# Rounding the last feed-forward's input inside the cross attention before it, closing the experts on three engines, and film matmuls ahead of the convolutions

## The diff under test

- The last cross attention also works on the feed-forward's input. On DVE, after the copy of a tile's heads, one of four parts is done for the chunk that is complete: the inverse square root without ACT (16 small steps), normalization with the block peaks, the scales, the spread. POOL rounds the piece after a tile's bias, and DVE finishes it into `xq[c]`. This is done for chunks 0 to 2. The last chunk is done in parts within the feed-forward's loop; the feed-forward begins with the turn of `xq[0]`. ACT no longer takes a square root and no longer normalizes there.
- The experts are closed on three engines: PE adds x and the two replies by identity matmuls in PSUM, ACT copies the sum to x, DVE takes the statistics of it and writes the moments one chunk behind.
- In the mix all four `film_out` come before the convolutions.

```diff
@@ -1556,14 +1556,12 @@
                             last = pe.matmul(p_y[rows, d, :], toeplitz.matrix[rows, :, d], film.mod[rows, :, d], start=True, stop=True)
                     last.then_inc(conv_done, 1)
-                film_out(0)
-                film_out(1)
+                for c in range(NC):
+                    film_out(c)
                 for loaded in toeplitz.loaded:
                     pe.wait_ge(loaded, 16 * S // toeplitz.GROUPS)
                 for b in range(NC):
                     convolved(b)
-                    if b < 2:
-                        film_out(b + 2)
             @block.scalar
             def _(act):
...
@@ -2125,6 +2125,17 @@
                         down(j, e)
                     for n, room in enumerate((p_h[0], p_h[1], p_g[0])):
                         level3.turn(pe, n, room)
+                    pe.wait_ge(b_read, NC)
+                    pe.wait_ge(xT_ready, J)
+                    pe.wait_ge(y_ready, J)
+                    flat = lambda ap: ap.rearrange("p t d -> p (t d)")
+                    for c in range(NC):
+                        pe.matmul(p_new[c][:], core.ident[:], flat(core.x[:, c * TC:(c + 1) * TC, :]), start=True, stop=False)
+                    for c in range(NC):
+                        pe.wait_ge(replies_loaded[c], 32)
+                        for k in range(2):
+                            last = pe.matmul(p_new[c][:], core.ident[:], flat(replies[:, k, c * TC:(c + 1) * TC, :]), start=False, stop=(k == 1))
+                        last.then_inc(summed, 1)
                 @block.scalar
                 def _(act):
...
@@ -2143,6 +2154,9 @@
                         act.activation(g[j % 2], h[j % 2], ACT.Gelu).then_inc(g_ready, 1)
                     for n, room in enumerate((p_h[0], p_h[1], p_g[0])):
                         level3.keep(act, n, room)
+                    for c in range(NC):
+                        act.wait_ge(summed, c + 1)
+                        act.copy(core.x[:, c * TC:(c + 1) * TC, :].rearrange("p t d -> p (t d)"), p_new[c][:]).then_inc(x_kept, 1)
                 @block.vector
                 def _(dve):
...
@@ -2189,13 +2203,19 @@
                         dve.tensor_scalar(outbox[:, j, :], p_y[j % 2][:, 0:D], inbox[:, j, D + 1:D + 2], None, ALU.mult).then_inc(y_ready, 1)
                         if j % 2 and j // 2 < level3.PIECES:
                             level3.piece(dve, j // 2)
-                    dve.wait_ge(b_read, NC)
+                    def moments(c):
+                        dve.wait_ge(stats_ready, c + 1)
+                        for t in range(c * TC, (c + 1) * TC):
+                            dve.bn_aggr(core.mv[:, t, :], new_stats[:, t, :])
                     for c in range(NC):
-                        at = slice(c * TC, (c + 1) * TC)
-                        dve.wait_ge(replies_loaded[c], 32)
-                        dve.tensor_tensor(replies[:, 0, at, :], replies[:, 0, at, :], replies[:, 1, at, :], ALU.add).then_inc(summed, 1)
-                        dve.wait_ge(summed, c + 1)
-                        store(dve, c, lambda out: dve.tensor_tensor(out, core.x[:, at, :], replies[:, 0, at, :], ALU.add))
+                        dve.wait_ge(x_kept, c + 1)
+                        for t in range(c * TC, (c + 1) * TC):
+                            last = dve.bn_stats(new_stats[:, t, :], core.x[:, t, :])
+                        last.then_inc(stats_ready, 1)
+                        if c:
+                            moments(c - 1)
+                    moments(NC - 1)
 WEIGHTS = (("d2v", 96 * 128), ("img", 128 * 128), ("txt", 128 * 128), ("att0", 128 * 64), ("att1", 128 * 64),
...
@@ -3048,6 +3069,9 @@
                 for t in range(NT):
                     normalized(t)
                     with_bias(t)
+                    if t > TC and t % TC == 0:
+                        ahead.round(pool, t // TC - 2)
+                ahead.round(pool, NC - 2)
             @block.vector
             def _(dve):
...
@@ -3101,7 +3125,22 @@
                 def moments(t):
                     dve.wait_ge(stats_ready, t + 1)
-                    dve.bn_aggr(core.mv[:, t, :], stats[:, t, :])
+                    dve.bn_aggr(core.mv[:, t, :], stats[:, t, :]).then_inc(moved, 1)
+                def rounded_input(t):
+                    c, part = divmod(t - TC - 1, TC)
+                    if part == 0:
+                        dve.wait_ge(moved, (c + 1) * TC)
+                        ahead.root(dve, c)
+                    if part == 1:
+                        if c:
+                            ahead.finish(dve, c - 1, xq)
+                        ahead.normed(dve, c)
+                        ahead.peaks(dve, c)
+                    if part == 2:
+                        ahead.scales(dve, c)
+                    if part == 3:
+                        ahead.spread(dve, c)
                 normed(0)
                 normed(1)
...
@@ -3112,6 +3151,8 @@
                 for t in range(NT):
                     if t:
                         heads(t - 1)
+                    if t > TC:
+                        rounded_input(t)
                     if t + 1 < NT:
                         maximum(t + 1)
                         shift(t + 1)
...
@@ -3126,7 +3167,9 @@
                         moments(t - 1)
                     if t + 1 < NT:
                         totals(t + 1)
+                rounded_input(NT)
                 heads(NT - 1)
+                ahead.finish(dve, NC - 2, xq)
                 output(NT - 1)
                 stats_of(NT - 1)
                 moments(NT - 1)
...
@@ -3307,12 +3352,17 @@
         return wide(ap[:].unsqueeze(2), [P, self.nb, BLOCK])
     def split(self, dve, m, x, gscale):
+        self.peaks(dve, m, x)
+        self.scales(dve, m, gscale)
+        self.spread(dve, m, x, gscale)
+    def peaks(self, dve, m, x):
         st = Steps(dve, self.steps, m * self.STEPS)
+        st.done(dve.tensor_reduce(self.amax, self.blocks(x), AX.X, ALU.max, apply_absolute_value=True))
+    def scales(self, dve, m, gscale):
+        st = Steps(dve, self.steps, m * self.STEPS + 1)
         amax, power, least, step, sc8, inv = self.amax, self.power, self.least, self.step[:], self.sc8[:], self.inv[:]
-        a, big = self.a[:], self.big[:]
-        st.done(dve.tensor_reduce(amax, self.blocks(x), AX.X, ALU.max, apply_absolute_value=True))
         st.done(dve.tensor_scalar(amax, amax, 1.0 / FP4_MAX, gscale, ALU.mult, ALU.mult))
         st.done(dve.tensor_scalar(amax, amax, FP8_MAX, 0.0, ALU.min, ALU.max))
         st.done(dve.tensor_scalar(power.bitcast(I32), amax.bitcast(I32), POWER, None, ALU.bitwise_and))
...
@@ -3340,7 +3394,67 @@
         return dve.tensor_tensor(self.blocks(out), self.blocks(self.a[:]), self.across(self.sc8), ALU.mult)
-def stage_l3_ffn(core, out_dram, written):
+class LastInput:
+    ROOT = 16
+    def __init__(self, core, s, chunks):
+        self.core, self.first = core, chunks[0]
+        self.x = core.stream
+        self.fx = Fp4Blocks(s, "x", CH)
+        self.xn = s.sb("x_xn", [P, TC, D])
+        self.v, self.y, self.half = (s.sb(f"x_{n}", [P, TC]) for n in ("var", "root", "half"))
+        self.root_steps, self.xn_ready, self.xq_ready = s.sem("x_root_steps"), s.sem("x_xn_ready"), s.sem("x_xq_ready")
+    def root(self, dve, c):
+        st = Steps(dve, self.root_steps, (c - self.first) * self.ROOT)
+        v, y, half = self.v[:], self.y[:], self.half[:]
+        st.done(dve.tensor_scalar(v, self.x.mv[:, c * TC:(c + 1) * TC, 1], EPS, None, ALU.add))
+        st.done(dve.tensor_scalar(half.bitcast(I32), v.bitcast(I32), 1, None, ALU.logical_shift_right))
+        st.done(dve.tensor_scalar(half, half, HALF_EXPONENT, None, ALU.mult))
+        st.done(dve.reciprocal(y, half))
+        for n in range(4):
+            st.done(dve.tensor_tensor(half, y, y, ALU.mult))
+            st.done(dve.scalar_tensor_tensor(half, half, -0.5, v, ALU.mult, ALU.mult))
+            out = self.x.rstd[:, c * TC:(c + 1) * TC] if n == 3 else y
+            st.done(dve.scalar_tensor_tensor(out, half, 1.5, y, ALU.add, ALU.mult))
+    def normed(self, dve, c):
+        x = self.x
+        if c > self.first:
+            dve.wait_ge(self.fx.split_done, c - self.first)
+        for i in range(TC):
+            t = c * TC + i
+            last = dve.tensor_scalar(self.xn[:, i, :], x.data[:, t, :], x.mv[:, t, 0:1], x.rstd[:, t:t + 1], ALU.subtract, ALU.mult)
+        last.then_inc(self.xn_ready, 1)
+        dve.wait_ge(self.xn_ready, c - self.first + 1)
+    def flat(self):
+        return self.xn[:].rearrange("p i d -> p (i d)")
+    def peaks(self, dve, c):
+        self.fx.peaks(dve, c - self.first, self.flat())
+    def scales(self, dve, c):
+        self.fx.scales(dve, c - self.first, self.core.w("l3f", "s_in"))
+    def spread(self, dve, c):
+        if c > self.first:
+            dve.wait_ge(self.xq_ready, c - self.first)
+        self.fx.spread(dve, c - self.first, self.flat(), self.core.w("l3f", "s_in"))
```

(74 more changed lines are left out.)

## The program it belongs to

```python
# L1_xattn: FiLM of the state-space output (inputs normalized, S4D as a causal convolution over 64 positions)
y = s4d(x, log_dt, A_re, A_im, C_re, C_im, D_skip)
scale_out, shift_out = jnp.split(c_t @ W_film_out + b_film_out, 2, axis=-1)
y = y * (1.0 + mod_gate * scale_out) + mod_gate * shift_out
xt = x_text + y
...
# L1_ffn: top 2 of 8 experts; each token gets the weighted sum of two answers
out = jnp.einsum('ted,te->td', y, combine)
...
# L3_xattn: 16 heads of 64, sequences of 64
sim = jnp.einsum('bhid,bhjd->bhij', q, k) * SCALE
attn = jax.nn.softmax(sim, axis=-1)
out = jnp.einsum('bhij,bhjd->bhid', attn, v)
return out.transpose(0, 2, 1, 3).reshape(B, Sq, INNER) @ w_o + b_o
...
# L3_ffn
def fake_quant_nvfp4(x, global_scale):
    xb = x.reshape(sh[:-1] + (sh[-1] // BLOCK, BLOCK))          # blocks of 16
    amax = jnp.max(jnp.abs(xb), axis=-1, keepdims=True)
    sc = jnp.clip(amax / FP4_MAX * global_scale, 0.0, FP8_MAX)
    sc8 = sc.astype(jnp.float8_e4m3fn).astype(jnp.float32)
    dq = sc8 / global_scale
    a = jnp.clip(jnp.abs(xb) / jnp.where(dq == 0.0, 1.0, dq), 0.0, FP4_MAX)
    q = jnp.sign(xb) * _FP4_VALS[jnp.digitize(a, _FP4_MIDS)]
    return (q * dq).reshape(sh)
gate_out = nvfp4_linear(x, gate_w, s_in[0])
up_out = nvfp4_linear(x, up_w, s_in[0])
return nvfp4_linear(jax.nn.silu(gate_out) * up_out, down_w, s_in_down[0])
...
x = x + _L1_ffn_ref(_layernorm(x), ...)
x = x + _L3_xattn_ref(_layernorm(x), ctx, ...)
x = x + _L3_ffn_ref(_layernorm(x), ...)
```

## The kernel as it stood

| what | before |
|---|---|
| time, median of 3 runs | 1134.46 us (1131.89 to 1135.89) |
| the profiled execution | 1131.25 us, its span 1129.5 us |
| PE busy | 744.5 us (66%), 7859 matmuls |
| DVE busy | 746.6 us (66%), 2335 instructions |
| ACT busy | 410.4 us (36%) |
| POOL busy | 377.2 us (33%) |
| mean granted clock of PE | 0.752 of full speed |

### One profiled run, no edit

One profiled execution on the slowest core, in us unless ns is written; L12 is line 12 of the kernel. 1 busy time (PEld: TensorE's weight loads), 2 busy tenths in 40 slices (PEclk: granted clock), 3 DMA queues, 4 the chain that ended last, 5 costly groups with the idle time before them and its releaser, 6 DMA issues. The chain is left out here.

```text
span 1129.5 us, 21570 instructions
## 1 busy us (share of the span) xinstructions
PE 744.5 (66%) x7859; PEld 549.2 (49%) x7859; DVE 746.6 (66%) x2335; ACT 410.4 (36%) x789; POOL 377.2 (33%) x470
## 2 busy tenths in 40 slices
PE   4887587566667866462899156449799999922322
PEld 2555344345445844431898045225687878611111
DVE  4898488699992346555787655665365656459985
ACT  3788522333322053321232322325344444332221
POOL 3563899233333040065344000010021212114544
PEclk9999799555556679555999658659799999965555
DMA  8400000011000050013543200000000000000000
GB/s 307 180 2 2 0 1 1 19 54 55 28 2 1 2 93 1 1 68 91 183 152 125 82 1 1 0 1 0 1 2 3 3 2 2 2 1 0 10 9 19
DMA packets 23418, 42.54 MB, mean 38 GB/s; under 512 B 2658, under 2 KB 13507, under 8 KB 22580
## 3 DMA queue, kind: packets, MB, share of 16 engines
q1 hardware_dynamic: 21044, 36.50, 9.7%
q0 software_dynamic: 2272, 4.69, 1.3%
HBM read 22.56 MB, written 8.40 MB: 27 GB/s over the span
## 5 line engine op out<-in xcount | busy, mean ns | idle before, releaser
L3040 POOL TENSOR_TENSOR l3x_probs<-l3x_E,l3x_inv 128x1024 f32<-128x1024 f32 x16 | 30.9, 1932 | 103.4 <-DVE l3x_inv L3079 103.4
L362 ACT ACT_TABLE_LOAD x9 | 11.5, 1283 | 140.9 <-PEq L151 140.9
L3065 DVE TENSOR_REDUCE l3x_top<-l3x_p_s 128x8 f32<-128x512 f32 x32 | 20.6, 687 | 59.5 <-PE l3x_p_s L2911 59.5
L2054 POOL DMA_INDIRECT moe_replies<-l1gb_inbox x39 | 37.9, 972 | 56.7 <-DVE l1gb_inbox L2189 51.8
L2143 ACT ACTIVATE l1gb_hidden<-l1gb_hidden 128x512 f32<-128x512 f32 x39 | 24.6, 630 | 75.0 <-DVE l1gb_hidden L2175 70.5
L2100 PE MATMUL l1gb_p_h<-l1gb_xT,l1gb_w_now 128*128 128x128 f32 x312 | 44.6, 288 | 6.6 <-issue 4.6
L680 POOL TENSOR_TENSOR l0x_kspread<-l0x_kT,l0x_groupmask 128x512 f32<-128x512 f32 x32 | 32.7, 1042 | 40.9 <-ACT l0x_kT L604 40.8
L963 PE MATMUL l0f_p_h<-l0f_hpad,l0f_taps 128*128 128x512 f32 x96 | 43.2, 596 | 3.4 <-DVE l0f_hpad L1025 3.4
L3402 PE MATMUL l3fb_p_h<-identity_bf,l3fb_hq 128*128 128x128 bf16 x64 | 8.3, 311 | 55.6 <-DVE l3fb_hq L3340 55.6
L2100 PEld LDWEIGHTS l1gb_p_h<-l1gb_xT,l1gb_w_now 128*128 128x128 f32 x312 | 39.5, 198 | 10.6 <-issue 8.8
L2109 PE MATMUL l1gb_p_y<-params_l1w,l1gb_hidden 128*128 x312 | 41.1, 275 | 0.8 <-ACT l1gb_hidden L2143 0.8
(11 more groups left out here) (657 smaller groups left out, 2409.8 us busy)
## 6 DMA issues: line engine op xcount, KB each, us to landing
l1gb_w_now<-params_l1w SPq DMA_DIRECT2D x39, 256.0 KB, 2.5
params_l1w<-in_l1w SPq DMA_DIRECT2D x2, 2048.0 KB, 12.0
l_toeplitz<-s4d_lags SPq DMA_DIRECT2D x64, 64.0 KB
moe_slots<-l1f_blank SPq DMA_DIRECT2D x1, 2535.0 KB, 16.1
l1gb_inbox<-moe_slots SPq DMA_DIRECT2D x9, 260.0 KB, 5.3
params_l3x<-in_l3x SPq DMA_DIRECT2D x1, 2048.0 KB, 22.3
l1g_rows<-moe_replies SPq DMA_DIRECT2D x8, 256.0 KB, 5.1
params_l2x<-in_l2x SPq DMA_DIRECT2D x1, 1028.5 KB, 16.0
```

Of the source, the lines that this page charges most:

```text
L2054: pool.indirect_dma_start(moe.replies[:, :], bass.IndirectOffsetOnAxis(inbox[:, j, D:D + 1].bitcast(I32), 0), outbox[:, j, :], None).then_ ...
L3040: pool.tensor_tensor(Pn[:], E[:], wide(inv[:].rearrange("p a j -> p j a").unsqueeze(3), [P, J, 2, S]), ALU.mult)\
```

## On the chip

The edit saved 1.3% of the run time.

The changed kernel takes 1119.7 us (median of 4 runs, 1116.3 to 1123.35) against 1134.7 us before (1131.89 to 1135.89, 4 runs). The ratio is 0.9872, 95% interval 0.9841 to 0.9903: 15 us or 1.3% faster. The prediction of 1113 us had the direction and its range (1107 to 1120) just holds the median; but of the 21 us that its sum named, 6 are missing. The profiled execution took 1116.3 us, its span 1114.6 us.

What follows compares the result with a forecast made beforehand. It took PE to bound the last cross attention and the mix, DVE the feed-forward's loop and the experts' close; savings of 14 + 1.5 + 3.5 + 2 = 21 us, less some noise, gave 1113 us, range 1107 to 1120.

Steps and rivals of the forecast that it cites:

- the 21 us that its sum named: Whole kernel: 14 for head less tail, 1.5 loop, 3.5 film matmuls, 2 close; less some noise.
- The added work fits DVE's gap and PE should not notice: Last cross attention: the largest added DVE part, about 3 us, fits the 3.72 us wait per token tile; PE sets the pace.
- Head less tail saves 14 us: Feed-forward's head: 20.4 us from last moments to first product falls to about 5; less the tail, 14 us saved.
- The tail: End of the last cross attention: third piece's spread, POOL's rounding and finish push the last tile back 1 to 1.5 us.
- In the loop two pieces are replaced by one with its root: 1.5 us more saved: Feed-forward's loop, taken as bound by DVE: one piece with its root replaces two, saving 1.5 us more.
- The film matmuls ahead save 3.5 us: Mix, PE the chain: film matmuls put ahead take under 2 us per 8, not 3.78; 3.5 us saved if convolutions keep rate.
- The close saves 2 us: Experts' close, a DVE chain: 1.5 us a chunk leaves DVE, cold PE needs nearly 2 us a chunk; 2 us saved.

## Review

### Why the prediction was right in its direction and too high in its gain

The kernel became 15 us faster (1134.7 to 1119.7 us), and the main cause is that the last feed-forward no longer starts with a serial chain. From the last moments of the cross attention to the first product of the feed-forward 20.4 us had passed; now it is 4.2 us, since the first three quarters of the input are rounded in the cross attention. With that rounding put back and the rest of the change kept, the kernel took 1128.5 us, and 8.8 of the 15 us were gone. Against the kernel before, the traces show 16.2 us won at the head, less 0.5 us in the tiles, 2.3 in the last tile and 4.9 in the feed-forward's loop, which is 8.5 us; against the run with the rounding put back, whose last tile was shorter, they show 6.8.

Point by point:

- **"The added work fits DVE's gap and PE should not notice": right.** DVE got some 23 us more to do in 163 us, and fifteen tiles took 163.5 in place of 163.0 us. PE kept its granted clock of 1.00 in them. The gap of 3.72 us in front of a tile's maximum was used down to 0.32 us, and POOL stood idle beside nearly all of the small steps there.
- **"Head less tail saves 14 us": right.** 16.2 - 2.3 = 13.9 us. The tail was said to cost 1 to 1.5 us; it cost 2.3 against the kernel before and 3.9 against the run with the rounding put back (16.6, 14.3 and 12.6 us). In the last tile the clock stood at 0.50 for 4 us in all five profiled runs with the rounding there, at about 0.8 in the kernel before and at 1.00 with the rounding put back; that the added work brings the lower clock was not tested.
- **"In the loop two pieces are replaced by one with its root: 1.5 us more saved": wrong, and this is the step that failed.** The loop became 4.9 us longer, from 114.7 to 119.6, which is 6.4 us off and as much as the missing gain of 6. The count of instructions was right and the durations were not: the sum left out that DVE waits while POOL rounds. A step of 4 to 32 columns with its operands in SBUF takes some 0.2 us by itself, and beside POOL it cost 1.0 to 1.25. The last chunk's root took 7.1 us, its normalization 3.98 for four tiles. In the kernel before, the small steps of the loop's two pieces began at 1024.7 and 1052.2 us, when POOL was idle, and the normalization was ACT's; of the hidden layer's small steps, which did run beside POOL, all but one read or wrote PSUM and took 0.2 to 0.3 us.
- That POOL is the cause is shown. With the same instructions in the same order, but POOL rounding 16 columns in place of 512 in the first two pieces, the root took 3.2 us, the normalization 1.11, and the loop 7.0 us less; the kernel took 1115.3 us. With the root moved to where DVE waits for the first Silu and POOL is idle, it took 3.2 us, the loop lost 6.3 and the kernel took 1112.8 us. With the scratch of the scale steps in PSUM four steps fell from 1.2 to 0.2 us each, though 2.3 us of wait went on to three later instructions that read SBUF only; the loop was 1.6 us shorter, and the time stayed at 1120.3 us.
- Of the wait some was given back. The last chunk's work takes 21.6 us of DVE's time in the loop (7.10 + 4.74 + 8.05 + 1.67 from the timeline) against 11.5 us of the two pieces and three finishes before, 10.1 more. As an estimate, with the durations that the same instructions have where POOL is idle it would take 9.7 us (3.9 less for the root, 2.9 for the normalization, 4.0 for the scale steps, 1.1 for the last product), 1.8 less than before and close to the 1.5 forecast. The hidden layer's own steps, which used to stand beside POOL's rounding of x and of the hidden piece queued behind it, got 5.1 us cheaper (by mean times eight: 607 to 308, 929 to 693, 1352 to 1251 ns). The difference, 5.0 us, is the 4.9 of the loop.
- **"The film matmuls ahead save 3.5 us": right.** 13.02 us for 32 became 8.94: all but the first eight now cost 1.73 us for eight, where those between the convolutions had cost 3.78. The convolutions kept their rate (28.4 us for 512), and the stretch became 4.2 us shorter.
- **"The close saves 2 us": too high.** I took nearly 2 us a chunk on PE for the low clock; that is the high clock's price (3.60 us for two chunks), and at the low one two chunks took 6.72 us, 3.36 each, more than the 3.0 us a chunk that the DVE chain had taken. Where PE began at the low clock the stretch took 14.3 to 14.6 us, against 14.5 before; where the clock was high from the start it was 12.7 and 13.1. Why it was high in two runs and low in three is not shown. With the close alone put back the kernel took 1121.8 us, a difference from 1119.7 that the intervals don't part. Its worth, some 0 to 2 us, is not shown more closely.

The groups view of the loop, by form, shows the two kernels' same instructions side by side. Before (line, engine, operation, out and in, count; busy us, mean ns; idle before):

```profile
L3325 DVE TENSOR_SCALAR l3fb_h_a<-l3fb_h_a 128x1024 f32<-128x1024 f32 x8 | 7.4, 929 | 0.3
L3321 DVE TENSOR_TENSOR l3fb_h_sc<-l3fb_h_sc,l3fb_h_step 128x64 f32<-128x64 f32 x8 | 4.9, 607 | 0.3
L3320 DVE TENSOR_TENSOR l3fb_h_sc<-l3fb_p_small,l3fb_h_step 128x64 f32<-128x64 f32 x8 | 1.8, 224 | 0.3
```

and after:

```profile
L3379 DVE TENSOR_SCALAR l3fb_h_a<-l3fb_h_a 128x1024 f32<-128x1024 f32 x8 | 5.5, 693 | 0.3
L3371 DVE TENSOR_TENSOR l3fb_h_sc<-l3fb_h_sc,l3fb_h_step 128x64 f32<-128x64 f32 x8 | 2.5, 308 | 0.3
L3429 DVE TENSOR_SCALAR l3fb_x_xn<-x,x_mean_var,x_rstd 128x128 f32<-128x128 f32 x4 | 4.0, 1056 | 0.0
L3366 DVE TENSOR_SCALAR l3fb_x_small<-l3fb_x_small,params_l3f 128x32 f32<-128x32 f32 x1 | 1.2, 1246 | 0.0
```

The sign was there to be read: in the kernel before, a step of 64 columns with both inputs in SBUF had a mean of 607 ns, while its neighbour of the same size with one input in PSUM took 224.

### What to carry to other kernels

Before small steps are moved behind an instruction that starts POOL, look at the mean of steps of the same size there: where one with all its operands in SBUF stands well above its neighbour with an operand in PSUM, suspect a wait for POOL. Put such steps where POOL is idle; if they must run beside it, take operands in PSUM, but follow the chain to its end, as the wait may only move to the next instruction. Work hidden in a gap is cheap only in that gap: three quarters of the rounding cost 0.5 us over fifteen tiles of the cross attention, and the last quarter 5 us net in the loop.

### What was not expected of the hardware

- A DVE step on 4 columns took 0.16 us, or 0.97 to 1.25 us beside POOL operations of 1.24 us each; each of the four long steps ends with a POOL operation, so here it waited for about the rest of one; a reciprocal in the same place took 0.18. The Trainium skill, page "SBUF — State Buffer", section "Who interferes with whom", says that a tensor_scalar in a 2-port mode, or an instruction with two SBUF inputs beside a POOL instruction that reads SBUF, blocks until the other is done, and that one SBUF input outside those modes does not contend. The traces here agree, in both directions: the first scale step took 1.25 us with its scratch in SBUF and 0.25 us with it in PSUM. Which mode the small tensor_scalar steps run in, no trace shows.
- Identical code ran differently far ahead of the edits: the first cross attention, to the second stage's square root, took 105.5 us in three profiled runs and 108.0 to 109.5 in the other four, at a granted clock of 0.96 from 14 to 60 us in the three and 0.89 in the four. That is as large as a small part of this change, which is why the parts are read from their stretches. The four runs of the change itself spread over 7 us.
